# A selective scan: low rows on GpSimd, and the product with C on GpSimd in 4 of 32 units of a chunk

**Profiler page.** How to read it: one execution, slowest core, us unless ns; L and a number is a source line. 1 busy time by engine, 2 the same in 40 slices (tenths; PEclk the granted TensorE clock), 3 DMA queues, 4 the chain that set the end, 5 groups by cost and what they waited for, 6 DMA issues and landing times.

```text
span 1976.9 us, 26195 instructions
## 1 busy us (share of the span) xinstructions
PE 1827.5 (92%) x9417; PEld 1391.2 (70%) x9417; DVE 1368.7 (69%) x1867; ACT 935.9 (47%) x1776; POOL 577.7 (29%) x383
## 2 busy tenths in 40 slices
PE   7999899999797996998769999999999999998998
PEld 5788688888343543544327888888888887776887
DVE  6666756577999999989995566565676555666533
ACT  3442323333776766676533333232333338887322
POOL 1000604000487776876750000000000024555000
PEclk9999999999898998999999999999999998999999
DMA  5231244110221221221212132231221305552100
GB/s 189 78 105 62 88 150 118 65 61 25 65 69 57 67 70 52 66 65 63 104 44 84 39 104 80 86 102 65 65 73 52 62 1 130 113 111 64 35 11 22
DMA packets 84186, 146.39 MB, mean 74 GB/s; under 512 B 13848, under 2 KB 23704, under 8 KB 83544
## 3 DMA queue, kind: packets, MB, share of 16 engines
q1 hardware_dynamic: 84056, 144.72, 25.2%
HBM read 130.38 MB, written 14.29 MB: 73 GB/s over the span
## 4 chain that ended last, share of the span: by engine, by line
PE 74%; DVE 13%; issue 7%; ACT 6%; DMA 0%; POOL 0%; DVEq 0%; SPq 0%; ACTq 0%; POOLq 0%
PE psum L161 19%; PE psum L162 19%; PE psum L163 19%; DVE scan_state L1570 6%; PE psum L1390 5%; PE psum L1284 2%; PE psum L1944 1%; PE psum L1311 1%; DVE scan_state L1577 1%; PE psum L1370 1%; ACT psum L1497 1%; PE psum L1923 1%; DVE moe_hidden_lo L850 1%; PE psum L1961 1%; ACT attn_p L2092 1%
## 5 line engine op out<-in xcount | busy, mean ns | idle before, releaser
L1166 POOL TENSOR_TENSOR scan_state<-scan_delta_u,scan_B_rows 128x1024 f32<-128x1024 f32 x127 | 299.7, 2369 | 143.4 <-PE psum L1390 129.6
L161 PE MATMUL psum<-xnT_hi,moe_w_hi 128*128 128x512 f32 x800 | 317.9, 397 | 6.1 <-DVE xnT_lo L465 4.2
L162 PE MATMUL psum<-xnT_lo,moe_w_hi 128*128 128x512 f32 x800 | 315.4, 394 | 0.0
L163 PE MATMUL psum<-xnT_hi,moe_w_lo 128*128 128x512 f32 x800 | 313.0, 391 | 0.0
L1570 DVE TENSOR_TENSOR_SCAN scan_state<-psum,scan_state 128x1024 f32<-128x1024 f32 x128 | 292.2, 2283 | 2.3 <-ACT psum L1497 2.0
L777 ACT ACTIVATE moe_hidden<-psum 128x512 f32<-128x512 f32 x200 | 119.6, 598 | 367.5 <-PE psum L163 367.4
L827 DVE TENSOR_TENSOR moe_gated_up<-moe_gate_rows,psum 128x512 f32<-128x512 f32 x184 | 126.5, 688 | 211.4 <-PE psum L163 123.8
L1390 PE MATMUL psum<-scan_state,ident 128*128 128x512 f32 x512 | 255.8, 624 | 0.0
L161 PE MATMUL psum<-moe_w_hi,moe_hidden_hi 128*128 128x256 f32 x800 | 231.0, 289 | 15.9 <-DVE moe_hidden_lo L850 15.0
L413 POOL TENSOR_SCALAR rstd<-mean_var 128x2 f32<-128x2 f32 x48 | 10.5, 220 | 790.9 <-DVE mean_var L447 790.5
L163 PE MATMUL psum<-moe_w_hi,moe_hidden_lo 128*128 128x256 f32 x800 | 227.0, 284 | 0.0
(11 more groups left out here) (226 smaller groups left out, 3513.7 us busy)
## 6 DMA issues: line engine op xcount, KB each, us to landing
scan_B_rows<-scan_B SPq DMA_DIRECT2D x127, 256.0 KB, 3.1
moe_gate_rows<-gate_table SPq DMA_DIRECT2D x176, 128.0 KB, 2.9
moe_w_raw<-moe_pack SPq DMA_DIRECT2D x50, 384.0 KB, 3.8
attn_stack<-attn_rows SPq DMA_DIRECT2D x96, 128.0 KB, 5.4
moe_gate_rows<-gate_table SPq DMA_DIRECT2D x32, 224.0 KB, 3.0
ffn_w_raw<-ffn_pack SPq DMA_DIRECT2D x16, 384.0 KB, 3.4
moe_gate_rows<-gate_table SPq DMA_DIRECT2D x32, 160.0 KB, 2.7
moe_gate_rows<-gate_table SPq DMA_DIRECT2D x24, 192.0 KB, 3.0
```

The source lines that it names most:

```text
L161: e.matmul(out, wH, xH, start=start, stop=False)
L162: e.matmul(out, wH, xL, start=False, stop=False)
L163: return e.matmul(out, wL, xH, start=False, stop=stop)
L1166: e.tensor_tensor(self.st[q % self.NBUF][:], self.dtu[:, 2 * h:2 * h + 2, :], self.Bs[:, q % self.RING, :].unsqueeze(1).broadcast_to([P, 2 ...
```

**Starting point.**

| what | value |
|---|---|
| time, median of 3 runs | 1979.33 us (1977.91 to 1980.43) |
| time of the profiled execution | 1978.87 us |
| span of the profile | 1976.9 us |
| busy TensorE / VectorE / ScalarE / GpSimd | 1827.5 / 1368.7 / 935.9 / 577.7 us |
| mean granted TensorE clock, share of full | 0.978 |

**Reference program.**

```python
def _selective_scan(u, delta, A, Bm, Cm, D, gate):      # u: (8, 512, 256), 16 states
    def step(s, inp):
        u_t, d_t, B_t, C_t = inp
        dA = jnp.exp(d_t[..., None] * A)
        dBu = d_t[..., None] * B_t[:, None, :] * u_t[..., None]
        s = dA * s + dBu
        y = jnp.einsum('bin,bn->bi', s, C_t)
        return (s, y)
    ...
    y = ys.transpose(1, 2, 0) + D[:, None] * u
    return y * jax.nn.silu(gate)
...
ts, Bm, Cm = jnp.split(ssm_p, [R, R + N], axis=-1)
...
Bm = _rms(Bm, b_ln_w)
Cm = _rms(Cm, c_ln_w)
```

**Change tried.** The low rows of the next chunk are made by GpSimd after unit 28. In units 2, 18, 21 and 30 of each chunk GpSimd multiplies the states with C, behind its input product for the unit three ahead. For that the table in DRAM holds the rows of C beside those of B, and a DMA spreads one row over the partitions of a new single buffer. TensorE does not spread C for these units, and waits for GpSimd's product before it sums the unit.

```diff
--- before.py
+++ after.py
...
     NBUF = 4
     LAST = {4: ("g2", 0), 5: ("g3", 0), 23: (None, 0), 25: (None, 0)}
     RING = 4
+    POOLED = (2, 18, 21, 30)
     BOTH = "natural_log_exp_and_others"
     BANK = 7
     NORM = (RANK, 2 * NST)
...
         self.s_delta, self.s_dtu, self.s_Du = Sem(k, "delta"), Sem(k, "dtu"), Sem(k, "Du")
         self.s_dA, self.s_m, self.s_scan = Sem(k, "dA"), Sem(k, "m"), Sem(k, "scan")
         self.s_C, self.s_z, self.s_y, self.s_yg = Sem(k, "C"), Sem(k, "z"), Sem(k, "y"), Sem(k, "yg")
+        self.s_crow, self.s_zp = Sem(k, "crow"), Sem(k, "zp")
         self.s_o, self.s_tap, self.s_b0 = Sem(k, "o"), Sem(k, "tap"), Sem(k, "b0")
         tail.by_act, tail.s_pw = NCH - 1, Sem(k, "pw", 4, passes=NCH)
 
...
         self.mean = [new("mean_ts", [P, P]), new("mean_bc", [2 * NST, 2 * NST])]
         self.eps = new("eps", [P, 1])
         self.dtb, self.A, self.D = new("dt_bias", [P, IB]), new("A", [P, IB, NST]), new("D", [P, IB])
+        self.Cs = new("C_row", [P, CHUNK])
         self.eye, self.pick = new("state_pick_raw", [P, 2 * NST]), new("state_pick", [P, 2 * NST], F32R)
         assert a.off <= k.nc.sbuf_usable_end, a.off
         acc = Arena(k, tag)
...
 
         c, r = divmod(q, 2 * NST)
         return c, r // NST, r % NST
+
+    def pooled(self, q):
+
+        return q % self.UNITS in self.POOLED
+
+    def weighed(self, q):
+
+        n = sum(self.pooled(x) for x in range(q + 1))
+        return q + 1 - n, n
 
     def job(self, q):
         c, r = divmod(q, self.UNITS)
...
                           (self.mean[1], "mean_bc")):
             e.dma_start(dst[:], i[name]).then_inc(self.s_load.sem, 16)
 
+    def c_row(self, e, q):
+
+        used = self.weighed(q)[1] - 1
+        if used:
+            e.wait_ge(self.s_zp.sem, self.s_zp.at(used))
+        c, h, n = self.unit(q)
+        e.dma_start(self.Cs[:], self.table[c, NST + n].partition_broadcast(P)).then_inc(self.s_crow.sem, 16)
+
     def sync(self, e):
         for q in range(self.N):
             c, h, n = self.unit(q)
+            if q >= 2 and self.pooled(q - 2):
+                self.c_row(e, q - 2)
             if q == self.N - self.UNITS + 12 and self.next:
                 self.emptied(e)
                 self.next.first(e)
             if q % self.UNITS == 0:
                 e.wait_ge(self.s_nm.sem, self.s_nm.at(2 * c + 2))
-                e.dma_start(self.table[c], self.wt[1][0:NST, :]).then_inc(self.s_kept.sem, 16)
+                e.dma_start(self.table[c], self.wt[1][:]).then_inc(self.s_kept.sem, 16)
                 e.wait_ge(self.s_kept.sem, self.s_kept.at(16 * (c + 1)))
             if q > self.RING:
                 e.wait_ge(self.s_m.sem, self.s_m.at(q - self.RING + 1))
             if q:
                 e.dma_start(self.Bs[:, q % self.RING, :], self.table[c, n].partition_broadcast(P)
                             ).then_inc(self.s_B[q % self.RING].sem, 16)
+        for q in range(self.N - 2, self.N):
+            if self.pooled(q):
+                self.c_row(e, q)
         if self.tail.last:
             self.tail.sync(e)
 
...
                             self.Bs[:, q % self.RING, :].unsqueeze(1).broadcast_to([P, 2, CHUNK]),
                             ALU.mult).then_inc(self.s_m.sem, 1)
 
+        def weigh(q):
+            st, n = self.st[q % self.NBUF], self.weighed(q)[1]
+            e.wait_ge(self.s_scan.sem, self.s_scan.at(q + 1))
+            e.wait_ge(self.s_crow.sem, self.s_crow.at(16 * n))
+            e.tensor_tensor(st[:], st[:], self.Cs[:].unsqueeze(1).broadcast_to([P, 2, CHUNK]),
+                            ALU.mult).then_inc(self.s_zp.sem, 1)
+
         for slot in (0, 2):
             self.before.pool(e, NCH - 1, slot)
         for q in range(1, 3):
...
                 self.normed(e, c + 1, 1)
             if q + 3 < self.N:
                 inputs(q + 3)
+            if self.pooled(q):
+                weigh(q)
             if r in (6, 8, 9, 11):
                 (self.lose, self.lost, self.step, self.times_u)[(6, 8, 9, 11).index(r)](e, c, 1)
             if r in (24, 25, 26, 28) and c + 1 < NCH:
                 (self.lose, self.lost, self.step, self.times_u)[(24, 25, 26, 28).index(r)](e, c + 1, 0)
+            if r == 28 and c + 1 < NCH:
+                e.wait_ge(self.s_dtu.sem, self.s_dtu.at(2 * c + 3))
+                self.rows_lo(e, c + 1)
+                e.wait_ge(self.s_bc.sem, self.s_bc.at(c + 2))
             if r in (7, 14) and c:
                 self.tail.pool(e, c - 1, 0 if r == 7 else 2)
         if not self.next:
...
         if c:
             e.wait_ge(self.s_m.sem, self.s_m.at(self.UNITS * (c - 1) + NST * (h + 1)))
         e.tensor_tensor(self.dtu[:, m, :], self.delta[:, m, :], self.pair(c, h), ALU.mult).then_inc(self.s_dtu.sem, 1)
+
+    def rows_lo(self, e, c):
+
+        e.wait_ge(self.s_bH.sem, self.s_bH.at(c + 1))
+        e.tensor_tensor(self.bc[32:32 + 2 * NST, c % 2, :], self.wt[1][:], self.bc[0:2 * NST, c % 2, :].bitcast(F32),
+                        ALU.subtract).then_inc(self.s_bc.sem, 1)
 
     def first_steps(self, e):
 
...
             e.wait_ge(self.s_relu.sem, self.s_relu.at(2))
 
         def spread(q):
+            if self.pooled(q):
+                return
             c, h, n = self.unit(q)
             if q and q % self.UNITS == 0:
                 e.wait_ge(self.s_bc.sem, self.s_bc.at(c + 1))
...
         for q in range(self.N):
             c, h, n = self.unit(q)
             if n == 0 and q:
-                e.wait_ge(self.s_z.sem, self.s_z.at(q + 1))
+                e.wait_ge(self.s_z.sem, self.s_z.at(self.weighed(q)[0]))
                 spread(q + 1)
                 e.wait_ge(self.s_yg.sem, self.s_yg.at(2 * c + h))
             if n == 0:
...
                     x = e.matmul(ps[:, 4 + m, :], self.Dd[:, 2 * h + m, :], self.u(c, 2 * h + m), start=True, stop=False)
                 x.then_inc(self.s_Du.sem, 1)
             if n or not q:
-                e.wait_ge(self.s_z.sem, self.s_z.at(q + 1))
+                e.wait_ge(self.s_z.sem, self.s_z.at(self.weighed(q)[0]))
                 if q + 1 < self.N:
                     spread(q + 1)
+            if self.pooled(q):
+                e.wait_ge(self.s_zp.sem, self.s_zp.at(self.weighed(q)[1]))
             for m in range(2):
                 x = e.matmul(ps[:, 4 + m, :], k.ident[:], self.st[q % self.NBUF][:, m, :], start=False, stop=(n == NST - 1))
             x.then_inc(self.s_y.sem, 1)
...
         def rows_hi(c):
             e.wait_ge(self.s_nm.sem, self.s_nm.at(2 * c + 2))
             if c >= 2:
-                e.wait_ge(self.s_C.sem, self.s_C.at(self.UNITS * (c - 1)))
+                e.wait_ge(self.s_C.sem, self.s_C.at(self.weighed(self.UNITS * (c - 1) - 1)[0]))
             e.activation(self.bc[0:2 * NST, c % 2, :], self.wt[1][:], ACT.Copy).then_inc(self.s_bH.sem, 1)
 
         e.wait_ge(self.s_one.sem, self.s_one.at(3))
...
     def vector(self, e):
         k, ps = self.k, self.k.psum
 
-        def rows_lo(c):
-            e.wait_ge(self.s_bH.sem, self.s_bH.at(c + 1))
-            e.tensor_tensor(self.bc[32:32 + 2 * NST, c % 2, :], self.wt[1][:], self.bc[0:2 * NST, c % 2, :].bitcast(F32),
-                            ALU.subtract).then_inc(self.s_bc.sem, 1)
-
         def convolve(i):
 
             e.wait_ge(self.s_hp.sem, self.s_hp.at(i + 1))
...
                                  ALU.add).then_inc(self.s_scan.sem, 1)
 
         def weigh(q):
+            if self.pooled(q):
+                return
             st = self.st[q % self.NBUF]
             e.wait_ge(self.s_scan.sem, self.s_scan.at(q + 1))
-            e.wait_ge(self.s_C.sem, self.s_C.at(q + 1))
+            e.wait_ge(self.s_C.sem, self.s_C.at(self.weighed(q)[0]))
             e.tensor_tensor(st[:], st[:], ps[:, 6, :].unsqueeze(1).broadcast_to([P, 2, CHUNK]), ALU.mult).then_inc(self.s_z.sem, 1)
 
         def gate(c, h):
...
         e.memset(ps[:, 0:4, :].rearrange("p b (s t) -> p (b s) t", s=2)[:, :, 0], 0.0).then_inc(self.s_zero.sem, 1)
         e.wait_ge(self.s_nm.sem, self.s_nm.at(2))
         e.tensor_copy(self.bc[0:2 * NST, 0, :], self.wt[1][:]).then_inc(self.s_bH.sem, 1)
-        rows_lo(0)
+        self.rows_lo(e, 0)
         tail.both(e, NCH - 1, 1)
         self.first_steps(e)
         e.wait_ge(self.s_b0.sem, self.s_b0.at(1))
...
                 self.tail.stats(e, c - 1, 0 if r == 5 else 1)
             if c and r == 29:
                 self.tail.choose(e, c - 1, ps[:, self.BANK, :])
-            if r == 27 and c + 1 < NCH:
-                rows_lo(c + 1)
             if q == self.N - 6 and self.next:
                 self.next.lead_dve(e)
         gate(NCH - 1, 1)
...
         tails = [Tail(k, "t0_", entry=True, route=True)]
         pack = nc.dram_tensor("ffn_pack", [FFN_TILES, P, Glu.WCOLS], F32, kind="Internal").ap()
         gates = nc.dram_tensor("gate_table", [NEXP, TOK], F32, kind="Internal").ap()
-        states = nc.dram_tensor("scan_B", [NCH, NST, CHUNK], F32, kind="Internal").ap()
```

(1 more changed line is left out.)

**Predicted.** The prediction took VectorE to set the pace inside the scan. The low rows' gain of 23 us less charges of 21, 7 and 6 us gave -11 us, so 1990 us, range 1960 to 2001.

**After the run.** The kernel now needs 2.6% more time.

The changed kernel takes 2030.16 us (median of 4 runs, 2029.20 to 2031.38) against 1979.65 us before: 50.5 us or 2.6% slower, ratio 1.0257, 95% interval 1.0239 to 1.0274. The profiled execution has a span of 2029.6 us. From the start of the first scan to the start of the last, the scan stage takes 567.4 us in place of 521.3 us, so 46.1 us of the loss lie there. The first scan itself starts 5.4 us later in this pair of profiles (521.8 against 516.4 us), ahead of everything that the change touches.

What follows compares the result with a forecast made beforehand.

Steps and rivals of the forecast that it cites:

- the direction: Whole kernel: forecast slower, chance 0.60, against 0.30 faster and 0.10 the same.
- VectorE sets the pace, and the low rows are worth about 23 us: Scan: VectorE has little idle time; of 23.6 us holding it for the low rows' subtraction, about 23 us goes.
- The products do not come back as time, because of the order in the two queues: Scan: 16 products, 19.5 us, leave VectorE without gain; TensorE's in-order queue takes 8.5 us plus, against VectorE's 8.1 us.
- the queue that was forecast: Unit 18: GpSimd busy until 723.8, its product ends at 726.2, its sum at 728.1, 4.4 us later than before.
- The sum behind the wait, taken at 1.88 us: TensorE's sum of a unit given to GpSimd, behind the product with C, was counted at 1.88 us.
- The charge by unit: Delays from units given to GpSimd: 21 us for units 18 and 21, 7 us for unit 2, 6 us for unit 30.
- The charge for unit 2: Unit 2: 7 us, because it stands ahead of the output projection in three chunks.
- The range, 1960 to 2001 us: Whole kernel: the span of times forecast for the changed kernel, around 1990 us.
- the forecast of 1990 us: Whole kernel: 23 us gained, less charges of 21, 7 and 6 us, gives -11 us.

**Why the direction was right and the size wrong.**

The change made the kernel 50.5 us slower. The main cause: in four units of each chunk TensorE's sum had to wait for a GpSimd product that stood behind a 2.4 us input product in GpSimd's queue. TensorE takes units in order, so it idled 79.4 us over 16 waits, and VectorE's wait for the spread of C, behind those sums, rose from 16.0 to 63.3 us. Turning the order of GpSimd's two operations round, with nothing else changed, brought the time from 2030.2 to 1972.0 us. A second cost stands behind the wait, the lower clock at which TensorE then ran most of these sums: keeping it busy through the wait with matmuls of zeros gave 20.9 us back.

- **VectorE sets the pace, and the low rows are worth about 23 us: right.** With the low rows moved alone the kernel took 1955.2 us, 24.0 us less than before. Before, the subtraction in the second chunk began at 754.12 us and was done at 764.27 us, 10.15 us where the first of the four took 0.68 us; GpSimd's operations stood back to back from 752.11 to 763.72 us. The Trainium skill, "SBUF — State Buffer", section "SBUF: two separate sides", says that a VectorE operation with two SBUF inputs and a GpSimd operation that reads SBUF exclude each other for a whole instruction. The trace agrees that VectorE is held, and in this chunk the hold lasted longer than one instruction: VectorE got its turn only when the whole run of GpSimd's operations was over. In the third chunk the subtraction took 2.46 us, about what was left of one GpSimd operation.
- **The products do not come back as time, because of the order in the two queues: right.** With the products moved alone the kernel took 2046.3 us, 67 us more than before. The second unit given away in the second chunk shows the queue that was forecast: scan done at 742.8, GpSimd free at 746.7, product done at 749.1, 4.4 us of TensorE idle ahead of it.
- **The sum behind the wait, taken at 1.88 us: wrong, and the step that failed.** Behind the idle time TensorE's granted clock falls: over the sum of unit 2 in the third chunk it stands at 0.50, and the sum takes 3.78 us. The 16 sums took 25.6 us more than the 1.88 us each allowed. With matmuls of zeros that keep TensorE busy through the wait, 13 of 16 sums ran at full speed and the kernel took 2009.3 us: 20.9 us of the miss of 40. The trace before the change could have told it: behind the 10 us hold, in which TensorE idled 7.8 us, the first sum took 3.15 us for the same four matmuls, at a granted clock of 0.59. The Trainium skill, "TensorE: Matmul & The Clock Gate", section "HAM oscillation — how this bites in real kernels", describes a kernel whose bursts of matmuls each start at half clock because TensorE idled between them; the trace agrees, with 15 of 16 sums slow behind waits of 3.8 us or more. The sum behind the hold, in the kernel before (start, duration, engine, [idle before and its releaser]):

```profile
767.90 0.80 PE L1370 MATMUL psum<-scan_BC,scan_state_pick 128*128 128x512 f32 x1 [7.79 <-DVE scan_state L1577]
...
768.50 3.15 PE L1390 MATMUL psum<-scan_state,ident 128*128 128x512 f32 x4
```

- **The charge by unit: too small, and at units 2 and 30 not through the clock alone.** The starts of the scans with and without the change give what each unit cost. Unit 2 was charged 7 us and cost 23.1; units 18 and 21 were charged 21 us and cost 32.2; unit 30 was charged 6 us and cost 9.9 up to the last scan. With the matmuls of zeros in the wait, units 18 and 21 cost 19.5 us, close to their charge, but unit 2 still 15.3 us and unit 30 still 10.7 us, there with three of its four sums at the lower clock. The charge for unit 2 named the output projection in three chunks, yet unit 2 cost 4.6 us in the first chunk too, which has no such projection (3.4 us with the zeros). And in the third and the fourth chunk the projection behind the slow sum takes 4.74 us, with a clock of 0.76, in place of 3.62 us.
- **The range, 1960 to 2001 us: missed by 29 us.** Of the 40 us between the forecast of 1990 us and the result, 20.9 us are the clock. The kernel with the zeros still takes 2009.3 us, 19 us more than the forecast. By the starts of its scans 13 of these are the charges for units 2 and 30; another 7 us lie at the scans of units 25 to 30, the gain of the low rows aside, where nothing was charged and whose cause was not traced.

What stays open: why the turned order is still 17 us behind the low rows alone. Five sums at the lower clock and a wait of 37.2 us in all are part of it; no run separates the two there. Between the first scan and the last lie 10 of the 17 us (508.3 against 498.0 us). The 5.4 us ahead of the first scan were not traced either; in the profiles of the four experiments the first scan starts at 516.5 to 520.0 us.

**What to carry to other kernels.**

Before a product is moved off the engine that sets the pace, follow the whole ring that it closes, here GpSimd's queue, TensorE's order and the one PSUM bank for C, and ask in which place of the slower engine's queue it lands: that place was worth 58 us here, the saved work 16 x 1.22 = 19.5 us, and even in the better place the kernel was 17 us slower than with the products left on VectorE. When a change makes TensorE idle for some microseconds, price the matmuls behind the wait at the lower clock, from the slowest rows of the same matmul in the trace before. And try the parts of a change one by one: the low rows alone gain 1.1%.

**What was not expected of the hardware.**

The same wait does not always cost the same. Behind six waits of 3.77 us in the changed kernel the four matmuls of the sum took 2.92, 2.94, 3.38, 3.43, 3.78 and 1.98 us, so a price for the clock holds for the mean of many waits only. In the turned order, waits of 2.06 us left the sum at 1.98 us. Behind matmuls with a matrix of zeros the granted clock was 1.00, and 0.50 where TensorE idled 3.87 us between them and the sum.

VectorE, held by a run of GpSimd's operations, does not always get in between two of them. In the kernel before, two of the three holds lasted 10.34 and 10.15 us, the second of them through four of GpSimd's operations of 2.4 us and the end of a fifth. The third lasted 2.46 us: there VectorE did get in when one GpSimd operation ended, and GpSimd's next two took 5.12 us together in place of 4.64. What decides between the two outcomes no run shows. GpSimd's operations around the 10.15 us hold of the second chunk, and both engines at the hold of the third:

```profile
752.11 2.36 POOL L1166 TENSOR_TENSOR scan_state<-scan_delta_u,scan_B_rows 128x1024 f32<-128x1024 f32 x1
754.44 2.38 POOL L1213 TENSOR_TENSOR scan_delta<-scan_delta,scan_log 128x1024 f32<-128x1024 f32 x1
756.78 4.64 POOL L1166 TENSOR_TENSOR scan_state<-scan_delta_u,scan_B_rows 128x1024 f32<-128x1024 f32 x2
761.39 2.33 POOL L1221 TENSOR_TENSOR scan_delta_u<-scan_delta,scan_u 128x1024 f32<-128x1024 f32 x1
...
893.84 2.39 POOL L1213 TENSOR_TENSOR scan_delta<-scan_delta,scan_log 128x1024 f32<-128x1024 f32 x1
...
894.31 2.46 DVE L1550 TENSOR_TENSOR scan_BC<-scan_weighted,scan_BC 32x512 fp32r<-32x512 f32 x1
...
896.18 5.12 POOL L1166 TENSOR_TENSOR scan_state<-scan_delta_u,scan_B_rows 128x1024 f32<-128x1024 f32 x2
```
